# The square of the fp4 rounding in PSUM, and the turn of gate and up half a unit later

### What is the reference?

```python
def fp4_quant_dequant(x):                      # blocks of 16 along the last axis
    scale = max(max(abs(block)) / 6, 1e-12)
    idx = searchsorted(_MID, abs(block / scale))
    return _GRID[idx] * sign(block) * scale    # grid 0, .5, 1, 1.5, 2, 3, 4, 6

x  = x + selective_scan_layer(layernorm(x)) + tensor_train_ffn(layernorm(x))
xn = layernorm(x)                              # the second layer norm
h  = silu(q(xn) @ q(w_gate).T) * (q(xn) @ q(w_up).T)      # q = fp4_quant_dequant
x  = x + attention(xn) + q(h) @ q(w_down).T    # hidden 1024, inner 2816
```

### What was edited?

The square is written to PSUM instead of SBUF in the second layer norm (two places of two banks) and in gate/up (one place of two banks, so that the square of unit k waits for the rounding of unit k - 1). In attention it stays in SBUF. In gate/up the turn of unit k - 3 now stands between the two halves of unit k, where before the turn of unit k - 2 stood behind unit k; ScalarE's copy of the turned tile moves along.

```diff
@@ -798,16 +798,16 @@
                        Alu.mult).then_inc(P.sem("q_v"), 1)
 
 
-def q_square(P, act, k, w):
+def q_square(P, act, k, w, sq, slots):
+
     act.wait_ge(P.sem("q_v"), k + 1)
-    if k >= 2:
-        act.wait_ge(P.sem("q_rounded"), k - 1)
-    act.activation(slot(P.t["q_sq"], k % 2, 1024)[:, 0:w], slot(P.t["q_v"], k % 3, 1024)[:, 0:w], Act.Square,
-                   scale=F_S).then_inc(P.sem("q_sq"), 1)
-
-
-def q_round(P, dve, k, w):
-    v, sq = slot(P.t["q_v"], k % 3, 1024)[:, 0:w], slot(P.t["q_sq"], k % 2, 1024)[:, 0:w]
+    if k >= slots:
+        act.wait_ge(P.sem("q_rounded"), k - slots + 1)
+    act.activation(sq[:, 0:w], slot(P.t["q_v"], k % 3, 1024)[:, 0:w], Act.Square, scale=F_S).then_inc(P.sem("q_sq"), 1)
+
+
+def q_round(P, dve, k, w, sq):
+    v, sq = slot(P.t["q_v"], k % 3, 1024)[:, 0:w], sq[:, 0:w]
     dve.wait_ge(P.sem("q_sq"), k + 1)
     dve.scalar_tensor_tensor(v, sq, F_A, v, Alu.add, Alu.add)
     dve.drain()
@@ -815,6 +815,18 @@
         dve.wait_ge(P.sem("q_done"), k - 1)
     dve.scalar_tensor_tensor(slot(P.t["q_r"], k % 2, 1024)[:, 0:w], sq, F_A, v,
                              Alu.add, Alu.subtract).then_inc(P.sem("q_rounded"), 1)
+
+
+def sq_xn(P, i):
+    return P.bank(4 + 2 * (i % 2), 2)
+
+
+def sq_w(P, i):
+    return slot(P.t["q_sq"], i % 2, 1024)
+
+
+def sq_h(P, k):
+    return P.bank(6, 2)
 
 
 def q_scale_back(P, pool, k, w):
@@ -881,7 +893,7 @@
             dve.drain()
             q_head(P, dve, QX + i, xc, DM)
         if i >= 1:
-            q_round(P, dve, QX + i - 1, DM)
+            q_round(P, dve, QX + i - 1, DM, sq_xn(P, i - 1))
         if i + 4 < NT:
             lnc_stats(P, dve, i + 4)
 
@@ -904,7 +916,7 @@
                 act.wait_ge(P.sem("lnc_turned"), i - 1)
             act.copy(slot(t["xn2b"], i % 2, DM), slot(t["xc"], i % 8, DM)).then_inc(P.sem("lnc_cast"), 1)
         if 1 <= i <= NT:
-            q_square(P, act, QX + i - 1, DM)
+            q_square(P, act, QX + i - 1, DM, sq_xn(P, i - 1), 2)
             act.wait_ge(P.sem("lnc_turned"), i)
             act.copy(t["xn2T"][:].rearrange("p (c m) -> p c m", c=8)[:, :, (i - 1) * 128:i * 128],
                      P.bank((i - 1) % 2).bitcast(BF16).rearrange("p (c m) -> p c m", c=8)
@@ -1215,7 +1227,7 @@
                 att_take(P, act, g - 1)
             for p in at.get(V, ()):
                 if 1 <= p < N_PIECES + 1:
-                    q_square(P, act, QW + p - 1, pw(p - 1))
+                    q_square(P, act, QW + p - 1, pw(p - 1), sq_w(P, p - 1), 2)
                 if 3 <= p < N_PIECES + 3:
                     i = p - 3
                     act.wait_ge(P.sem("q_turned"), QW + i + 1)
@@ -1255,7 +1267,7 @@
                 dve.wait_ge(P.sem(f"w_in{p % 2}"), 16 * (p // 2 + 1))
                 q_head(P, dve, QW + p, slot(P.t["w_stage"], p % 2, 1024)[:, 0:pw(p)], pw(p))
             if 1 <= p < N_PIECES + 1:
-                q_round(P, dve, QW + p - 1, pw(p - 1))
+                q_round(P, dve, QW + p - 1, pw(p - 1), sq_w(P, p - 1))
         if g >= 1:
             att_norm(P, dve, g - 1)
     att_norm(P, dve, 31)
@@ -1336,13 +1348,15 @@
 
 def gu_tensor(P, pe):
     t = P.t
-    for k in range(NU + 2):
+    for k in range(NU + 3):
         if k < NU:
             s, w = k // 8, NSLICES[k // 8][1]
             pe.wait_ge(P.sem(f"gu_in{s % 2}"), 32 * (s // 2 + 1))
             if s == 0:
                 pe.wait_ge(P.sem(f"xq_in{k // 2}"), 16)
             for jj in range(2):
+                if jj == 1 and k >= 3:
+                    q_turn(P, pe, QH + k - 3, hw(k - 3), P.bank(4 + (k - 3) % 2))
                 i, tt = 2 * k + jj, 2 * (k % 8) + jj
                 if i >= 2:
                     pe.wait_ge(P.sem("gu_mult"), i - 1)
@@ -1352,13 +1366,13 @@
                                        slot(t[tile], s % 2, 4096)[:, kc * 512:kc * 512 + w],
                                        start=(kc == 0), stop=(kc == 7))
                 mm.then_inc(P.sem("gu_mm"), 1)
-        if k >= 2:
-            q_turn(P, pe, QH + k - 2, hw(k - 2), P.bank(4 + k % 2))
+        else:
+            q_turn(P, pe, QH + k - 3, hw(k - 3), P.bank(4 + (k - 3) % 2))
 
 
 def gu_scalar(P, act):
     t = P.t
-    for k in range(NU + 2):
+    for k in range(NU + 3):
         if k < NU:
             w = hw(k) // 2
             for jj in range(2):
@@ -1369,9 +1383,9 @@
                 act.activation(slot(t["g_s"], i % 2, 512)[:, 0:w], P.bank(i % 2)[:, 0:w],
                                Act.Silu).then_inc(P.sem("gu_silu"), 1)
         if 1 <= k < NU + 1:
-            q_square(P, act, QH + k - 1, hw(k - 1))
-        if k >= 2:
-            i = k - 2
+            q_square(P, act, QH + k - 1, hw(k - 1), sq_h(P, k - 1), 1)
+        if k >= 3:
+            i = k - 3
             act.wait_ge(P.sem("q_turned"), QH + i + 1)
             if i >= 3:
                 act.wait_ge(P.sem(f"hT_out{i % 3}"), 32 * (i // 3))
@@ -1395,7 +1409,7 @@
             dve.drain()
             q_head(P, dve, QH + k, hh[:, 0:2 * w], 2 * w)
         if k >= 1:
-            q_round(P, dve, QH + k - 1, hw(k - 1))
+            q_round(P, dve, QH + k - 1, hw(k - 1), sq_h(P, k - 1))
 
 
 def gu_gpsimd(P, pool):
```

### What did one profiled run look like?

One profiled execution on the slowest core, in us unless ns is written; L12 is line 12 of the kernel. 1 busy time (PEld: TensorE's weight loads), 2 busy tenths in 40 slices (PEclk: granted clock), 3 DMA queues, 4 the chain that ended last, 5 costly groups with the idle time before them and its releaser, 6 DMA issues.

```text
span 2619.5 us, 33238 instructions; the slowest of 8 cores (2594.4 to 2619.5 us)
## 1 busy us (share of the span) xinstructions
PE 1639.0 (63%) x10259; PEld 793.9 (30%) x10259; DVE 1859.3 (71%) x1695; ACT 1202.4 (46%) x1566; POOL 1222.3 (47%) x565
## 2 busy tenths in 40 slices
PE   0213677676766412577866656656648888874999
PEld 0211334343333211233322222222213343342444
DVE  4897999999999799233169898887747777772111
ACT  0274666655455234233257777778733333331000
POOL 4455888888888555100034444444424445441000
PEclk9955887878888755689878788898879999997999
DMA  3215010050100223765123333333353111104332
GB/s 82 65 49 123 23 33 27 23 97 17 33 25 25 80 49 68 113 117 110 28 65 85 85 85 97 94 93 87 81 143 127 61 61 61 45 30 104 140 136 98
DMA packets 214926, 194.26 MB, mean 74 GB/s; under 512 B 113889, under 2 KB 177954, under 8 KB 214754
## 3 DMA queue, kind: packets, MB, share of 16 engines
q1 hardware_dynamic: 191968, 182.56, 25.4%
q0 software_dynamic: 20912, 8.72, 2.9%
q10 hardware_dynamic: 1874, 0.87, 0.1%
HBM read 136.27 MB, written 56.16 MB: 73 GB/s over the span
## 4 chain that ended last, share of the span: by engine, by line
PE 28%; DVE 24%; ACT 13%; issue 11%; DVEq 9%; DMA 5%; POOL 5%; SPq 3%; ACTq 1%; POOLq 0%
DVE h_s L744 9%; PE ps L1351 7%; ACT prob L1211 7%; PE ps L1448 6%; DVE q_r L816 4%; DVEq L813 3%; POOL hc_s L758 2%; PE ps L1138 2%; POOL q_w L825 2%; PE ps L1452 2%; PE ps L987 2%; DVEq L1246 2%; DVE q_am L784 2%; DVEq L399 2%; SPq L1090 2%
## 5 line engine op out<-in xcount | busy, mean ns | idle before, releaser
L758 POOL TENSOR_TENSOR hc_s<-h_s,C_b 128x1024 bf16<-128x1024 f32 x256 | 549.6, 2147 | 131.3 <-DVE h_s L744 105.3
L1211 ACT ACTIVATE prob<-ps,shf_s 128x1024 bf16<-128x1024 f32 (+1 forms) x320 | 312.6, 1032 | 152.3 <-PE ps L1138 80.0
L674 ACT ACTIVATE dA_s<-delta_b,w_acol 128x1024 bf16<-128x1024 bf16 x256 | 291.3, 1141 | 136.2 <-DVE h_s L744 135.2
L825 POOL TENSOR_TENSOR q_w<-q_r,q_ns 128x1024 bf16<-128x1024 bf16 (+1 forms) x132 | 245.1, 1857 | 232.9 <-DVE q_r L816 232.9
L582 PE MATMUL ps<-diag,uT_s 128*128 128x128 bf16 x2048 | 187.4, 245 | 211.0 <-DVE h_s L744 208.8
L816 DVE SCALAR_TENSOR_TENSOR q_r<-q_sq,q_v 128x1024 bf16<-128x1024 f32 (+1 forms) x132 | 284.2, 2153 | 19.9 <-issue 1.5
L744 DVE TENSOR_TENSOR_SCAN h_s<-dA_s,carry,ps 128x1024 f32<-128x1024 bf16 x128 | 289.6, 2323 | 8.4 <-PE ps L582 8.0
L744 DVE TENSOR_TENSOR_SCAN h_s<-dA_s,ps 128x1024 f32<-128x1024 bf16 x128 | 282.8, 2264 | 15.6 <-PE ps L582 14.4
L797 POOL TENSOR_TENSOR q_v<-w_stage,q_rs 128x1024 f32<-128x1024 f32 (+1 forms) x68 | 148.9, 2190 | 241.4 <-DVE q_rs L789 241.4
L582 PEld LDWEIGHTS ps<-diag,uT_s 128*128 128x128 bf16 x2048 | 147.5, 110 | 335.8 <-issue 332.9
L812 DVE SCALAR_TENSOR_TENSOR q_v<-q_sq,q_v 128x1024 f32<-128x1024 f32 (+1 forms) x132 | 173.5, 1314 | 69.1 <-ACT q_sq L805 69.1
(11 more groups left out here) (161 smaller groups left out, 2808.4 us busy)
## 6 DMA issues: line engine op xcount, KB each, us to landing
w_stage<-w_gate SPq DMA_DIRECT2D x22, 512.0 KB, 3.9
w_stage<-w_up SPq DMA_DIRECT2D x22, 512.0 KB, 4.0
hq_t<-hq_scr SPq DMA_DIRECT2D x16, 704.0 KB, 4.2
hq_scr<-hT SPq DMA_DIRECT2D x80, 128.0 KB, 1.8
xa<-x SPq DMA_DIRECT2D x16, 512.0 KB, 7.2
C_b<-c_scr SPq DMA_DIRECT2D x32, 256.0 KB, 9.4
xp_s<-x SPq DMA_DIRECT2D x16, 512.0 KB, 4.7
x_scr<-xp_s SPq DMA_DIRECT2D x16, 512.0 KB, 3.3
```

The source lines that it names most:

```text
L674: act.activation(slot(t["dA_s"], s % 3, HF), slot(t["delta_b"], u % 2, HF), Act.Exp, scale=t["w_acol"][:, dc * 16 + n:dc * 16 + n + 1]).th ...
L758: pool.tensor_tensor(slot(P.t["hc_s"], s % 5, HF), slot(P.t["h_s"], s % 3, HF), slot(P.t["C_b"], n, HF), Alu.mult).then_inc(P.sem("sc_hc"), 1)
L825: pool.tensor_tensor(blocks(slot(P.t["q_w"], k % 3, 1024)[:, 0:w], w), blocks(slot(P.t["q_r"], k % 2, 1024)[:, 0:w], w), ns, Alu.mult).the ...
L1211: act.activation(slot(P.t["prob"], (2 * V + hh) % 4, 1024).rearrange("p (j m) -> p j m", j=2)[:, :, lo:512], P.bank(2 * hh, 2).rearrange(" ...
```

### How fast was the old version?

| | |
|---|---|
| time, median of 3 runs | 2621.31 us (2617.71 to 2621.86) |
| the profiled execution | 2624.04 us, span 2619.5 us |
| busy over the whole span | PE 63%, DVE 71%, ACT 46%, POOL 47% |
| gate/up, about 1950 to 2376 us of the span: from 2010 to 2320 us | PE 259.37, DVE 237.09, ACT 102.22, POOL 151.94 us of 310; granted clock 0.96 |
| gate/up, one unit of VectorE (L1393 to L816) without a pause | 2106.87 to 2114.47 us; its first rounding step, L812, has a mean of 1161 ns |
| second layer norm, chain of waits | two waits for the load of `xc`, 7.17 us (at 899.75) and 6.54 us (at 982.85) |

### What did the forecast say?

In gate/up TensorE sets the pace but waits for GpSimd's late tile; in the second layer norm VectorE is the limit. 2621 - 55 (gate/up) - 17 (layer norm) = 2549 us, 8 in 10 between 2530 and 2580.

### What happened to the run time?

Run time went down by 4.3%.

The kernel takes 2509.82 us (median; before, on the same chip, 2621.59 us): a ratio of 0.9574, 95% interval 0.9558 to 0.9591, or 112 us less. The range of the prediction, 2530 to 2580 us, lies above it.

What follows compares the result with a forecast made beforehand.

Steps and rivals of the forecast that it cites:

- The stalled rounding step: Gate/up: VectorE's second rounding step (2.68 us) stalls during GpSimd's SBUF product; square in PSUM makes it 1.2 us.
- The later turn: Gate/up: the turn comes some 3.5 us later in TensorE's order, more than the 2.97 us it waited.
- The gain of gate/up: Gate/up: nearly all of the turns' 70.7 us of waits go, less an allowance of 15, some 55 us.
- The allowance for the narrow units: Gate/up: 15 us of turn waits would stay in the narrow last units and at the ends.
- The layer norm, put at 17 us: Second layer norm: VectorE limits; 16 tiles x 1.5 = 24 us, 17 counted because loads come just in time already.
- The fear of a single slot for the square: Gate/up: ScalarE and VectorE wait for each other, silu late, 0.5 us a unit more: 2645 us; slower 0.03.

### Why was the prediction right in its direction and wrong in its size?

The prediction was 2549 us, 2530 to 2580; measured were 2509.82. It took 55 us off for gate/up and 17 for the second layer norm, and these stages gave 86.3 and 23.6.

**Main cause.** Gate/up fell from 444.9 to 358.6 us, because two delays on the way to TensorE's next turn (the eight transposes of a quantised tile) went away together: VectorE's second rounding step no longer stands still while GpSimd's product runs (2.68 to 1.22 us, with the square in PSUM), and the turn stands half a unit later. The turns' waits of 70.7 us went with them, and so did 16 us that matmuls, mostly behind such waits, had lost at TensorE's lower clock. With PSUM in gate/up alone the stage took 398.9 us, with the later turn alone 391.6. The second layer norm gave 23.6 us more, by the same shorter rounding step; with PSUM there alone the kernel took 21 us less and gate/up was untouched.

**The stalled rounding step: right.** The prediction read from one row that a step with two SBUF operands waits for GpSimd's SBUF product. The trace of the kernel before holds the counterpart in attention, where the same step on the same operands meets GpSimd at work and at rest (timeline):

```profile
...
1500.70 1.23 DVE L816 SCALAR_TENSOR_TENSOR q_r<-q_sq,q_v 128x1024 bf16<-128x1024 f32 x1
...
1502.13 1.93 POOL L825 TENSOR_TENSOR q_w<-q_r,q_ns 128x1024 bf16<-128x1024 bf16 x1 [3.24 <-DVE q_r L816]
...
1508.00 1.16 DVE L812 SCALAR_TENSOR_TENSOR q_v<-q_sq,q_v 128x1024 f32<-128x1024 f32 x1
1508.29 2.66 POOL L797 TENSOR_TENSOR q_v<-w_stage,q_rs 128x1024 f32<-128x1024 f32 x1 [4.23 <-DVE q_rs L789]
...
1509.31 2.72 DVE L816 SCALAR_TENSOR_TENSOR q_r<-q_sq,q_v 128x1024 bf16<-128x1024 f32 x1
...
```

At 1500.70 GpSimd is idle, and the step takes 1.23 us with both operands in SBUF. At 1509.31 GpSimd is in its product until 1508.29 + 2.66 = 1510.95, and the step ends at 1512.03, 1.08 us after that. So it isn't the operands' place in itself that costs 1.5 us, it is meeting GpSimd with both in SBUF. The whole trace of core 4 holds to it: of 116 full-width second steps 83 began while GpSimd's product ran, and each ended 1.08 to 1.09 us after that product; the other 33 took 1.22 to 1.23 us. In the kernel after, the 54 steps that began during the product with their square in PSUM took 1.22 to 1.23 us, and the 28 of attention, whose square is still in SBUF, 2.28 to 2.73. The first step does the same to GpSimd: it begins just ahead of the product (1508.00 and 1508.29 above) and holds it up. Before, the 81 products that began inside a first step took 2.37 to 2.81 us, the 35 others 1.92 to 1.94. The Trainium skill says this in "SBUF — State Buffer", Who interferes with whom: a VectorE instruction with two SBUF inputs contends with a GpSimd instruction that reads SBUF, the order of issue decides which of the two blocks, and a VectorE instruction with at most one SBUF input, outside its 2-port modes, does not contend. The traces agree in both directions: with the square in PSUM VectorE's second step went from 2683 to 1225 ns, and GpSimd's product from 2632 to 1933.

**The later turn: right, and needed.** With the shorter step alone the turns still waited, since GpSimd's scaling of the tile ends about 1.5 us after TensorE is through with its unit (16.34 us for two units). With the later turn alone TensorE's matmuls waited for VectorE's product instead, and two units took 16.19 us. Only both together leave TensorE's own 7.35 us, 14.70 for two.

**The gain of gate/up, put at 55 us: this is the step that failed.** Its term was the turns' wait of 70.7 us less an allowance of 15 for what would stay in the narrow last units and at the ends. Only 6.8 us of waits stood in their place afterwards, so 8 too much was taken off; and a second cost of the same waits, 16 us that the matmuls behind them lost at the lower clock, was put at nothing. The timeline of TensorE in the kernel before shows it:

```profile
...
2089.82 0.61 PE L835 MATMUL ps<-c_identb,q_w 128*128 128x128 bf16 x8 [2.91 <-POOL q_w L825]
2090.26 2.86 PE L1351 MATMUL ps<-wg_b,xqT 128*128 128x512 bf16 x8
2092.92 2.64 PE L1351 MATMUL ps<-wu_b,xqT 128*128 128x512 bf16 x8
2095.40 1.89 PE L1351 MATMUL ps<-wg_b,xqT 128*128 128x512 bf16 x8
...
2127.18 0.61 PE L835 MATMUL ps<-c_identb,q_w 128*128 128x128 bf16 x8 [2.81 <-POOL q_w L825]
...
```

After the wait that ends at 2089.82 two groups of eight matmuls take 2.86 and 2.64 us, where the next takes 1.89: the half rate for a while, with a granted clock of 0.61 from 2090.30 to 2093.50 us. From there to the next waiting turn, at 2109.34, it is 19.52 us; from that one, after which no group is slow, to 2127.18 it is 17.84. The difference of 1.68 us is the slow groups' excess over 1.89 (0.97 + 0.75 = 1.72), so it lies on the path. In gate/up 10 of the 20 waits of 2.8 us or more are followed by such groups; their excess, added up over the stage, is 18.8 us, a first one at the stage's start included. The windows of the kernel before show the same as a granted clock under 1 (of the two levels, 1.2 GHz for a part of the stretch and 2.4 for the rest):

```profile
...
2050.00:2075.00 25.00, 19.85 (x102) 9.27 (x103) 19.33 (x24) 8.11 (x10) 13.01 (x6) 0.93 0.23 74
2075.00:2100.00 25.00, 21.91 (x112) 10.01 (x111) 16.43 (x19) 7.62 (x11) 11.85 (x6) 0.93 0.08 26
2100.00:2125.00 25.00, 21.40 (x110) 9.72 (x108) 20.93 (x24) 8.88 (x12) 11.84 (x6) 1.00 0.23 73
...
```

After the change the stage runs at 2.4 GHz from 1950 us on:

```profile
...
2050.00:2075.00 25.00, 24.84 (x132) 11.88 (x134) 18.66 (x27) 10.54 (x14) 13.68 (x8) 1.00 0.36 116
...
2100.00:2125.00 25.00, 24.89 (x133) 11.85 (x133) 19.72 (x27) 9.24 (x13) 13.94 (x8) 1.00 0.19 60
...
```

Only at the start 2.8 us of excess are left. The Trainium skill says in "TensorE: Matmul & The Clock Gate", HAM oscillation, that idle gaps between groups of matmuls bring the lower clock back and that the next group pays for it; the trace agrees, for one wait of about 3 us in two. With either part alone (PSUM in gate/up: most waits 1.1 to 2.1 us; the later turn: 0.4 to 1.7) the clock was at 1.00 in all full-width units behind the start as well, and the slow matmuls of the whole stage cost 5.6 and 4.4 us. Each part alone thus removed most of the same loss, which is the larger part of why their gains, 46.0 and 53.3 us of stage time, add up to more than the 86.3 us of both.

The stage's account on core 4, from its first matmul to its last, 418.2 to 334.5 us: 70.7 us of turn waits gone, 18.8 - 2.8 = 16.0 us of half rate gone, 6.8 us of waits for VectorE's product added, together 80 of 84 us. The other 4 I have not split up. Ahead of this, the first matmul waited 17.6 us for its load instead of 20.3. Of the 31 us by which the 55 fell short, the lower clock is 16 and the allowance 8; the rest is those 4 and the load's 3.

**The allowance for the narrow units: wrong.** The narrow units were taken to keep their waits. Both parts helped them: from the first narrow matmul to the last they took 46.7 us before, 45.6 with PSUM in gate/up alone, 41.4 with the later turn alone and 37.5 with both, with waits for VectorE's product in place of the turn's.

**The layer norm, put at 17 us: too low by 7.** The rounding step fell from 2.74 to 1.22 us, 16 x 1.5 = 24 us, and the stage gave 23.6. I had taken 7 off since two loads stood on its chain of waits, so that they seemed to come just in time. The table of waits says otherwise (us in total, times, longest), first before, then after:

```profile
...
DVE bn L397 <- DMA xc<-x_scr: 10.4, 3, 8.0
...
```

```profile
...
DVE bn L397 <- DMA xc<-x_scr: 9.3, 2, 7.8
...
```

The wait for loads did not grow as the tiles came faster. It belongs mostly to one load at the start; the second of the two, 6.54 us of the chain before, is not on the chain after.

**The fear of a single slot for the square: unfounded.** The prediction's slow case was that ScalarE would wait for VectorE and VectorE for ScalarE, up to 2645 us. In the kernel after, ScalarE's squares waited 2.0 us in all for the one slot in the 40 full-width units, and TensorE's waits for VectorE's product come to 6.8 us, nearly all in the narrow units. The squares' row of groups, 1920 to 2250 us:

```profile
...
L806 ACT ACTIVATE ps<-q_v 128x1024 f32<-128x1024 f32 x40 | 40.9, 1022 | 2.0 <-DVE q_r L816 2.0
...
```

### What carries over to other kernels?

Look for a VectorE instruction that takes two lengths in one trace, and see whether the long ones end a fixed time after a GpSimd instruction; if so, put one of its two SBUF operands into PSUM, if the engine that makes it can write there. When several units are in flight, follow the chain over the whole loop: here the shorter step and the later turn alone gained 46 and 53 us of a stage, and only both, with 86, reached TensorE's own pace. Price a wait of TensorE by what the matmuls behind it cost as well, by comparing the loop with slow groups to the loop without.

### What did the runs show that was not expected?

- A wait of TensorE's of 2.8 us or more was followed by matmuls at the half rate in 10 cases of 20 in the kernel before, for 1.7 us of loss on the mean. Of the waits of 1.1 to 2.1 us between full-width units, with PSUM in gate/up alone, none was; of the shorter waits in its narrow units one of 2.15 us was. What decides it in a given case is not shown.
- Reading an operand from PSUM cost VectorE nothing here: 1161 ns for the first rounding step with the square in SBUF and in PSUM, and 1.23 and 1.22 us for the second, undisturbed.
- GpSimd's own product was held up as well, by the first rounding step, which begins just ahead of it: 2632 ns before, 1933 after.
